# Taking the unread TensorE products out of a four-layer kernel

**Profile.** The page is one execution under the profiler, slowest core; times in us unless marked ns, Lnnn a source line. Parts: engine busy times, 40 slices in busy tenths (PEclk is TensorE's granted clock), DMA queues, the critical chain, the costliest instruction groups (busy, mean ns, idle before and its releaser), DMA issues.

```text
span 245.9 us, 3383 instructions; the slowest of 8 cores (236.9 to 245.9 us)
## 1 busy us (share of the span) xinstructions
PE 228.6 (93%) x1171; PEld 161.5 (66%) x1171; DVE 170.5 (69%) x452; ACT 95.3 (39%) x186; POOL 35.1 (14%) x37
## 2 busy tenths in 40 slices
PE   8949999999999995999999999998989999689995
PEld 3527888877889863788988878773456543443453
DVE  1672878896513546655476869649987999878980
ACT  2486373447102114581234753434233503136221
POOL 1436201316004002220401010001002000011000
PEclk9986999999955586799799999999999999799999
DMA  6998000000000000000000000000000000000000
GB/s 108 273 326 267 15 0 0 1 3 0 4 0 0 0 0 0 0 3 0 4 0 0 0 4 0 1 3 0 0 0 0 3 0 0 0 1 3 0 21 21
DMA packets 3642, 6.52 MB, mean 27 GB/s; under 512 B 366, under 2 KB 2188, under 8 KB 3626
## 3 DMA queue, kind: packets, MB, share of 16 engines
q1 hardware_dynamic: 3626, 6.31, 9.0%
HBM read 6.05 MB, written 0.26 MB: 26 GB/s over the span
## 4 chain that ended last, share of the span: by engine, by line
PE 63%; DVE 24%; ACT 4%; issue 4%; DMA 2%; POOL 1%; SPq 1%; ACTq 0%; DVEq 0%; POOLq 0%
PE bank L537 14%; PE bank L74 8%; PE bank L75 7%; PE bank L76 7%; PE bank L487 6%; PE bank L762 4%; PE bank L735 3%; DMA X<-in_x 2%; PE bank L639 2%; PE bank L1161 2%; DVE diff_products L1278 2%; PE bank L474 2%; DVE diff_products L1324 1%; DVE fp_h_v L869 1%; DVE diff_scores L1286 1%
## 5 line engine op out<-in xcount | busy, mean ns | idle before, releaser
L495 ACT ACTIVATE moe_gelu<-bank,small 128x256 f32<-128x256 f32 x68 | 31.8, 473 | 62.5 <-PE bank L76 60.4
L1432 PE MATMUL bank<-ones 128*128 128x512 bf16 x220 | 54.3, 394 | 1.1 <-DVE moe_chosen L349 1.1
L74 PE MATMUL bank<-moe_xh,fc1h 128*128 128x256 f32 x126 | 45.8, 363 | 0.2 <-DVE moe_gated L508 0.2
L537 PE MATMUL bank<-moe_act,fc 128*128 128x256 f32 x136 | 41.5, 417 | 0.0
L508 DVE SCALAR_TENSOR_TENSOR moe_gated<-bank,small,moe_gelu 128x256 f32<-128x256 f32 x60 | 28.4, 479 | 16.5 <-ACT moe_gelu L495 16.3
L516 DVE SCALAR_TENSOR_TENSOR moe_act<-bank,small,moe_gated 128x256 f32<-128x256 f32 x60 | 28.1, 480 | 16.7 <-PE bank L487 9.0
L1432 PEld LDWEIGHTS bank<-ones 128*128 128x128 bf16 x220 | 22.2, 101 | 25.4 <-issue 4.4
L76 PE MATMUL bank<-moe_xl,fc1h 128*128 128x256 f32 x126 | 38.0, 301 | 0.0
L75 PE MATMUL bank<-moe_xh,fc1l 128*128 128x256 f32 x126 | 38.0, 301 | 0.0
L74 PEld LDWEIGHTS bank<-moe_xh,fc1h 128*128 128x128 f32 x126 | 26.5, 210 | 4.9 <-issue 1.7
L75 PEld LDWEIGHTS bank<-moe_xh,fc1l 128*128 128x128 f32 x126 | 26.5, 210 | 1.5 <-issue 0.8
(11 more groups left out here) (211 smaller groups left out, 315.5 us busy)
## 6 DMA issues: line engine op xcount, KB each, us to landing
load_fc<-in_fc1T SPq DMA_DIRECT2D x3, 512.0 KB, 11.2
fc<-in_fc2T SPq DMA_DIRECT2D x2, 384.0 KB, 11.8
ret_rope<-in_rope SPq DMA_DIRECT2D x1, 512.0 KB, 10.0
load_fc<-in_fc1T SPq DMA_DIRECT2D x1, 384.0 KB, 7.8
ret_attn_w<-in_attnW SPq DMA_DIRECT2D x1, 384.0 KB, 13.8
fp4w_gate_up<-in_wgu SPq DMA_DIRECT2D x1, 384.0 KB, 10.2
fc<-in_fc2T SPq DMA_DIRECT2D x1, 320.0 KB, 9.6
X<-in_x SPq DMA_DIRECT2D x2, 128.0 KB, 4.2
```

The lines of the kernel that those rows point to most:

```text
L74: pe.matmul(out, w_hi, x_hi, start=start, stop=False)
L495: act.activation(self.GS[:, g % self.GATES, :], self.gx_bank[g % 2][:, 0:CN], ACT.Gelu, bias=self.env.b1[:, i, 1:2]).then_inc(self.gelu_do ...
L537: pe.matmul(y, env.fc2[:, i * P:(i + 1) * P], self.A[:, g % self.ACTS, :], start=(i == 0), stop=(i == SLOTS - 1)).then_inc(self.y_step, 1)
L1432: pe.matmul(self.env.banks[bank][:, 0:4 * P].rearrange("p (k n) -> p k n", k=4), ones, ones.unsqueeze(1).to_broadcast([P, 4, P]), start=Tr ...
```

**Timings so far.**

| | before |
|---|---|
| median of 3 runs | 246.35 us (244.1 to 259.83) |
| profiled execution, its own time | 247.66 us |
| its span, slowest core | 245.9 us |
| mean granted TensorE clock of that core | 0.914 |
| TensorE busy | 228.6 us (93%) |
| of that the unread products (L1432) | 54.3 us, x220, mean 394 ns |
| VectorE busy | 170.5 us (69%) |
| chain that ended last, whole span | PE 63%, DVE 24%, ACT 4%, issue 4% |

**Task.**

```
x = L0_attn_X                                # 16 x 256 x 128
x = x + 0.5 * _L0_ffn_ref(_layernorm(x))     # 15 experts, top 3, and a shared one; exact gelu
x = x + _L0_attn_ref(_layernorm(x))          # retention, 8 heads of 16
x = x + 0.5 * _L0_ffn_ref(_layernorm(x))
x = x + 0.5 * _L1_ffn_ref(_layernorm(x))     # fp4 blocks of 16: quantize, gate/up, silu, down
x = x + _L1_attn_ref(_layernorm(x))          # differential attention over the 8 heads of one token
x = x + 0.5 * _L1_ffn_ref(_layernorm(x))
```

**Modification.** All calls of `pe_keep` are removed. Nothing else is changed: order, waits and all other instructions of the five engines stay.

```diff
         self.pe_first(pe)
-        self.pe_keep(pe, 7, 18)
         moe.pe_turn_x(pe, 0)
-        self.pe_keep(pe, 7, 2)
         moe.pe_gate_up(pe, 0, 0)
         moe.pe_logits(pe, 0)
         moe.pe_gate_up(pe, 0, 1)
-        self.pe_keep(pe, 7, 10)
         moe.pe_turn_comb(pe, 0)
...
         fp4.pe_up(pe, 0, 0)
-        self.pe_keep(pe, 4, 4)
         fp4.pe_gate(pe, 0, 1)
         fp4.pe_up(pe, 0, 1)
-        self.pe_keep(pe, 4, 10)
         fp4.pe_turn_x(pe, 1)
-        self.pe_keep(pe, 4, 2)
...
         fp4.pe_up(pe, 1, 1)
-        self.pe_keep(pe, 4, 21)
         fp4.pe_turn_h(pe, 0)
-        self.pe_keep(pe, 4, 3)
         fp4.pe_down(pe, 0)
         fp4.pe_turn_h(pe, 1)
-        self.pe_keep(pe, 4, 3)
         fp4.pe_down(pe, 1)
         diff.pe_turn_x(pe, 0)
-        self.pe_keep(pe, 4, 2)
         diff.pe_project(pe, 0, 0)
...
         diff.pe_values(pe, 1)
-        self.pe_keep(pe, 4, 74)
         diff.pe_turn_a(pe, 0)
-        self.pe_keep(pe, 4, 2)
         diff.pe_out(pe, 0)
-        self.pe_keep(pe, 4, 18)
         diff.pe_turn_a(pe, 1)
-        self.pe_keep(pe, 4, 2)
         diff.pe_out(pe, 1)
...
         fp4.pe_up(pe, 3, 1)
-        self.pe_keep(pe, 4, 9)
         fp4.pe_turn_h(pe, 2)
-        self.pe_keep(pe, 4, 3)
         fp4.pe_down(pe, 2)
-        self.pe_keep(pe, 4, 14)
         fp4.pe_turn_h(pe, 3)
-        self.pe_keep(pe, 4, 3)
         fp4.pe_down(pe, 3)
```

More of the change, by code:

```diff
@@ L1692, in pe_program @@
         diff.pe_values(pe, 1)
-        self.pe_keep(pe, 4, 74)
         diff.pe_turn_a(pe, 0)
-        self.pe_keep(pe, 4, 2)
         diff.pe_out(pe, 0)
-        self.pe_keep(pe, 4, 18)
         diff.pe_turn_a(pe, 1)
-        self.pe_keep(pe, 4, 2)
         diff.pe_out(pe, 1)
         fp4.pe_turn_x(pe, 2)
-        self.pe_keep(pe, 4, 2)
         fp4.pe_gate(pe, 2, 0)
         fp4.pe_up(pe, 2, 0)
-        self.pe_keep(pe, 4, 6)
         fp4.pe_gate(pe, 2, 1)
         fp4.pe_up(pe, 2, 1)
-        self.pe_keep(pe, 4, 2)
         fp4.pe_turn_x(pe, 3)
-        self.pe_keep(pe, 4, 2)
         fp4.pe_gate(pe, 3, 0)
```

**Outcome.** The kernel now needs 3.6% more time.

| | before | after |
|---|---|---|
| median | 246.35 us (5 runs, 244.1 to 259.83) | 255.08 us (5 runs, 254.33 to 273.05) |
| ratio after to before | | 1.036, 95% interval 1.0268 to 1.0453 |
| profiled execution, its own time | 247.66 us | 254.33 us |
| its span, slowest core | 245.9 us | 252.5 us |
| mean granted TensorE clock of that core | 0.914 | 0.814 |

The kernel became slower by 3.6%, though it does 220 products fewer. Some executions are slow ones, mostly with one die at a lower clock than the other: the ratios leave them out, 273.05 us is one, three of the four with only the beginning's calls out are, and all six with only the nine calls ahead of the attention out count as such, so that their ratio does not compare undisturbed executions.

What follows compares the result with a forecast made beforehand. VectorE was taken to set the pace from 164 us, with short TensorE pieces on the chain between its stages. +9.3, -1.7, +2.5 and +1 us net +11, shaded by one: 246.35 + 10 = 256 us, 8 in 10 between 250 and 262.

Steps and rivals of the forecast that it cites:

- The clock falls through most of the last third: Last third, and earlier the first microseconds: TensorE's clock falls to its lower level, half the speed; +10 us, 256 us in all.
- TensorE's pieces on the chain, 11.6 us, 80% of them doubled: Last third: wanted TensorE pieces on the chain that ends last take 5.4 + 3.9 + 2.3 us; 80% doubled costs +9.3 us.
- bursts that win the clock back: Whole sum: net +11 us is shaded by one microsecond because bursts of products win the clock back.
- The removed products on the chain: Last third: removed products hold 5.4% of 8 us and 12.8% of 10 us of the chain, so -1.7 us.
- Gate and up products partly out of hiding: Four-bit layers: gate and up products, mostly hidden behind VectorE, partly come out at half clock; +2.5 us for both passes.
- The beginning: Kernel start: first transposes and first product run slow ahead of the routing chain; +1 us, an estimate.
- The rival, 244.6 us: Wanted bursts alone hold the clock up, only the 1.7 us of removed products counts; no own chance, within 2%: 0.17.

**Why the prediction was right on the time, and which of its terms were not.**

**The main cause.** Without the unread products the clock of TensorE falls to its lower level in the last third, and the wanted products that VectorE waits for run at about half speed. Between 188 and 211 us the granted clock went from 0.99 to 0.75, and from 240 us on it was 0.50, its lower level. The same six down products of the four-bit layer took 1.60 us before and 2.94 us after, and the time from the copy of the experts' last output to the end (the tail) went from 81.5 to 88.8 us, in the median of the cores. With only the calls of the last third out that time is 88.8 us too, and with all 220 products kept but cut from 512 to 16 columns it is 88.7 us. The kernel went from 246.35 to 255.08 us, a ratio of 1.036 (1.0268 to 1.0453).

The Trainium skill's page "TensorE: Matmul & The Clock Gate", section "What's actually happening", says that the default state is throttled and that activity releases the throttle. These runs agree: in the kernel after, the clock was 0.50 between 211 and 221 us, where TensorE was busy for 2.77 of the 10 us, and it went from 0.50 to 0.99 at 186 us, when TensorE had been busy without a break for two microseconds.

**The clock falls through most of the last third.** So the prediction, with the price put at 10 us and 256 us in all. It falls, to 0.50 between 211 and 221 us and to the end from 240 us on; over the whole tail of the slowest core its mean is 0.68. The price on the chain was 7.2 us; the medians lie 8.7 us apart. The difference of 1.5 us is not explained by the last third; it is within the interval of the ratio (0.0268 and 0.0453 of 246.35 us are 6.6 and 11.2 us), and the experts' last copy starts at times that lie 7 to 9 us apart from core to core in either kernel. So it is luck in part that the forecast came within 1 us of the 255.08 us: the sum was 3 us too high, and with the measured 7.2 us it would have said 253.6 us.

**TensorE's pieces on the chain, 11.6 us, 80% of them doubled: +9.3 us forecast, +5.3 us measured.** This is the term that missed. A whole piece at the lower clock did grow by what was assumed: 1.62 to 2.94 us is 81%, 0.67 to 1.13 us 69%. But 5.0 of the 11.6 us did not start at the upper clock or did not end at the lower. The attention's first turns and output products (0.69 + 0.43 + 0.43 + 0.43 + 0.36 = 2.34 us) ran low already on the core of before from which the forecast was made, and grew by 0.46 us only. The 74 products issued for this wait ran out 2.58 us before the turned output could start. After that pause the clock was low on five of the eight cores and up on three. Core 0 and core 6 of the kernel before, the turn (start us, busy us; in brackets the idle time before it) and then a window of each (stretch, length, busy us of PE, PEld, DVE, ACT and POOL with their instructions, granted clock, DMA share, GB/s):

```profile
211.05 0.69 PE L1363 MATMUL bank<-small,diff_a_normed 128*128 128x128 f32 x2 [2.58 <-DVE diff_a_normed L1356]
...
203.09 0.44 PE L1363 MATMUL bank<-small,diff_a_normed 128*128 128x128 f32 x2 [2.58 <-DVE diff_a_normed L1356]
...
211.00:212.00 1.00, 0.95 (x4) 0.58 (x4) 1.00 (x1) 0.22 (x1) 0.00 (x0) 0.50 0.00 0
...
203.00:204.00 1.00, 0.87 (x4) 0.36 (x4) 1.00 (x2) 0.38 (x1) 0.00 (x0) 1.00 0.00 0
```

The three cores with the clock up have a tail 1.0 us shorter. And the second chunk's down products with what follows to the attention's start (1.60 + 0.38 + 0.71 = 2.69 us) took no longer than before, as the clock had come back behind a burst of wanted products ahead of them, from 0.50 to 0.99 at 186 us in the kernel after (same columns):

```profile
184.00:186.00 2.00, 2.00 (x11) 2.00 (x11) 0.34 (x1) 0.00 (x0) 0.00 (x0) 0.50 0.00 0
186.00:188.00 2.00, 1.26 (x11) 1.01 (x10) 1.09 (x7) 0.86 (x2) 0.69 (x1) 0.99 0.00 0
```

The prediction took one microsecond off for bursts that win the clock back; with the pieces that were low before it should have been four.

**The removed products on the chain, -1.7 us forecast, -0.4 us measured.** They held 0.43 + 0.85 + 0.43 us there, but under each group of them ScalarE copied the turned tile that the next product needs. With them gone the copy stands on the chain (0.39 us, and 0.04 us to start): 1.71 less 3 x 0.43 leaves 0.4 us. What is named on a chain is what ended last, and the next one may be right behind it.

**Gate and up products partly out of hiding, +2.5 us forecast, +2.3 us measured.** In the first pass of the four-bit layer it was they, 1.10 us. In the second it was not: they ran at a granted clock of 1.00 from 227 to 237 us and stayed hidden, and the 1.22 us came with the third chunk's down products, now on the chain at 2.94 us, in front of an add that stands in VectorE's order ahead of the last rounding. The size was near, the cause half right.

**The beginning, +1 us forecast, 0 measured.** The first products did run slow: between 8 and 15 us a product of the first gate and up products took 645 ns in the mean, against 402 ns before. But the routing waits for VectorE, which normalizes the second chunk before it takes the logits, and the turned weights came at 15.7 to 16.6 us after and 15.2 to 16.7 us before. Behind them the clock was low in both kernels, 0.54 after and 0.60 before between 15 and 20 us. With these three calls alone out, the first copy of the experts' output started at 45.5 to 47.0 us over the cores, before at 46.1 to 46.9 us, and the tail was 80.5 to 81.6 us, as before.

**The rival, 244.6 us: the wanted bursts hold the clock up.** They win it back in two places on the slowest core of the kernel after, at 186 us ahead of the second chunk's down products, and at 227 us in the gate and up products behind the attention. What they don't do is carry it over the waits: in both places it fell again, and the turns and down products that end such a wait took 1.13 and 2.94 us at the end of the kernel, in place of 0.67 and 1.62 us. With only the nine calls behind the attention out it was the same: the clock was 1.00 from 228 to 232 us, TensorE idle from 230 to 232 us, and the last down products took 2.94 us.

**What to carry to other kernels.**

Where TensorE does short pieces between another engine's stages, the clock counts for exactly those pieces: work out what they take at both levels, row by row, and look whether each stands at the upper clock now, before any share is doubled. Filling a wait pays only for the wanted products behind it. The 51 products ahead of the attention bought 3.2 us, the 43 behind it 3.1 to 3.8 us, and the 96 in the attention's long wait 1.3 us, so the fill belongs where a wait ends in much wanted work on the chain. And it has to last: in the kernel before it ran out 2.58 us ahead of the attention's output, which cost 1.0 us on five of eight cores. Whether a longer fill there wins that back was not tried. When the slowest core's time varies, measure a stretch between two marks on every core: here most cores then fell within 0.1 or 0.2 us of each other, or into two groups 1.0 us apart that a window of the clock told from each other, where whole executions blurred a microsecond or two.

**What the runs showed of the hardware.**

**A recorded clock of 1.00 at the start of a trace is not the upper clock.** The kernel after, its windows from 5 to 15 us and then its first gate and up products from 8 to 15 us (busy us, mean ns), and last those of the kernel before:

```profile
5.00:10.00 5.00, 2.77 (x8) 2.04 (x9) 2.42 (x12) 1.73 (x5) 1.11 (x2) 1.00 0.94 236
10.00:15.00 5.00, 2.31 (x7) 1.62 (x7) 4.83 (x18) 3.82 (x5) 2.72 (x2) 1.00 0.98 308
```

```profile
L474 PE MATMUL bank<-moe_xt,load_fc 128*128 128x256 f32 x8 | 3.9, 645 | 0.5 <-ACT moe_xt L362 0.5
```

```profile
L474 PE MATMUL bank<-moe_xt,load_fc 128*128 128x256 f32 x8 | 2.2, 402 | 0.0
```

Both traces record 1.00 there. The kernel before has 656 ns for the same line from 14.5 to 22 us, where its clock is recorded as 0.60 and 0.71: 645 ns is the lower level. Durations tell the level there, and not the record.

**A product's time has a part that does not shrink with its columns.** The unread products took 379 ns in the median with 512 columns and 169 ns with 16. The Trainium skill's page "TensorE: Matmul & The Clock Gate", section "Single matmul latency", gives (398 + N)/2.4 ns for a product of N columns at the upper clock. By that an estimate is 379 and 172.5 ns; the traces agree, the second within 2%.

**The same program's cores part in the retention, before and after alike.** Cores 0 and 1 of the kernel before, 60 to 90 us:

```profile
60.00:90.00 30.00, 30.00 (x137) 25.23 (x135) 12.62 (x28) 6.12 (x14) 2.92 (x1) 0.66 0.00 1
...
60.00:90.00 30.00, 26.76 (x155) 21.28 (x153) 17.92 (x54) 8.60 (x19) 4.33 (x3) 0.93 0.00 1
```

Clocks of 0.66 and 0.93 with TensorE busy for 30.00 and 26.76 us of the 30, and last expert copies at 164.4 and 155.7 us. In the kernel after, core 4 had 0.66 in this window and core 0 had 0.89, with last copies at 163.8 and 157.8 us. So 8.7 us of a core's time, as much as the whole change costs, are decided ahead of the last third; why the cores part was not tried.
